# Two attention layers over 16 samples on one core: another order of work on GpSimd, ScalarE, VectorE and TensorE

### What is the reference?

```python
# layer 0, per sample
g_x = g_w @ ctx + g_b; theta_x = theta_w @ x + theta_b; phi_x = phi_w @ ctx + phi_b
W = theta_x.T @ phi_x / 512
x1 = batchnorm(w_w @ (W @ g_x.T).T + w_b) + x
# layer 1, per sample: 16 heads of 32
a = layer_norm(ctx) * gamma + beta
Q, K, V = x1 @ Wq.T, a @ Wk.T, a @ Wv.T
attn = softmax(Q @ K.T * 32 ** -0.5 + mask)
out = x1 + tanh(gate) * ((attn @ V) @ Wo.T)
```

### What does the change do?

GpSimd cuts ctx before the low part of x. In the first turn the ctx parts are cut on VectorE among the maxima, the second half of the K moves goes from ScalarE to GpSimd, ten of the 24 V passes go among the scores, and wo is cut later. TensorE does score 0 ahead of the last group of weighted values. VectorE evicts phi and g one maximum earlier each. The exp/ln table load moves into the first turn. In the last turn half of the output projection goes behind transposed scores 13 and 14.

```diff
@@ GpSimd
-                    elif half == 1:
+                    elif half == 1 and cb is not None:
                         after(pool, k_moved[0], nb, 4)
...
                     cut_low(2)
+                    for j in range(4):
+                        k_move(1, j)
+                    after(pool, k_moved[1], nb, 4)
                     make_rstd(pb)
+                    x_high(pb)
+                    x_low(pb)
                     cut_low(3)
...
-                if pb is not None:
+                if pb is not None and cb is not None:
                     x_high(pb)
-                    x_low(pb)
                     c_high(pb)
                     c_low(pb)
+                    x_low(pb)
+                if pb is not None:
                     phi_g_parts(pb)
@@ ScalarE
-            act.preload_act_table_set("natural_log_exp_and_others")
...
                         cut_high(1)
                         cut_high(2)
+                        act.preload_act_table_set("natural_log_exp_and_others")
...
-                    if not attends:
-                        for j in range(4):
-                            k_move(1, j)
...
-                    if not attends:
-                        cut_high(3)
-                        values(0)
-                        values(1)
                     for n in range(8):
                         exp_sums(n)
-                        if attends and n == 3:
+                        if n == 3:
                             values(0)
+                        if not attends and n == 4:
+                            cut_high(3)
                     log_sums(0)
-                    if attends:
-                        values(1)
+                    values(1)
@@ VectorE
+            def c_high(s):
+                after(dve, V_full, s, 0)
+                dve.tensor_copy(cs[:, 0, :], cin[:, :, :].rearrange("p k n -> p (k n)")).then_inc(cH_done[0], 1)
+
+            def c_low(s):
+                after(dve, cH_done, s, 1)
+                dve.tensor_tensor(cs[:, 1, :], cin[:, :, :].rearrange("p k n -> p (k n)"),
+                                  cs[:, 0, :].bitcast(F32), ALU.subtract).then_inc(cL_done[0], 1)
...
+                if pb is not None and not attends:
+                    stats(pb)
+                    normalise(pb)
+                if projects:
+                    maximum(0)
+                    maximum(1)
                     if attends:
                         q_move(1, 2)
                         q_move(1, 3)
-                if pb is not None and not attends:
-                    stats(pb)
-                    normalise(pb)
-                if projects:
-                    maximum(0)
-                    maximum(1)
                 if attends:
                     out_low(1)
                 if projects:
-                    for n in range(2, 9):
+                    for n in range(2, 7):
                         maximum(n)
+                if pb is not None and not attends:
+                    c_high(pb)
+                if projects:
+                    maximum(7)
+                if pb is not None and not attends:
+                    c_low(pb)
+                if projects:
+                    maximum(8)
...
                     shifts(nb, 0)
+                if pb is not None:
+                    phi_g_out(pb, 0)
+                if projects:
                     maximum(11)
                 if pb is not None:
-                    phi_g_out(pb, 0)
+                    phi_g_out(pb, 1)
                 if projects:
                     maximum(12)
                     shift_rows(nb, 0)
-                if pb is not None:
-                    phi_g_out(pb, 1)
@@ TensorE
+                    if not projects and k in (13, 14):
+                        o_matmuls(12 * (k - 13), 12 * (k - 13) + 6)
...
-                    v_matmuls(0, 4 if attends else 24)
-                if attends and projects:
-                    attend(G - 1)
+                    v_matmuls(0, 4 if attends else 14)
 
                 for n in range(H if projects else 0):
                     scores(n)
+                    if attends and n == 0:
+                        attend(G - 1)
                     if attends and n < 5:
                         v_matmuls(4 * n + 4, 4 * n + 8)
+                    if not attends and n < 5:
+                        v_matmuls(2 * n + 14, 2 * n + 16)
...
-                    for half in range(2):
-                        for i in range(KC):
-                            o_matmuls(12 * i + 6 * half, 12 * i + 6 * half + 6)
+                    for i in range(KC):
+                        o_matmuls(12 * i + 6, 12 * i + 12)
```

More of the change, by code:

```diff
@@ L932, in turn @@
                     q_low(1)
-                    if attends:
-                        q_move(1, 2)
-                        q_move(1, 3)
                 if pb is not None and not attends:
@@ L941, in turn @@
                     maximum(1)
+                    if attends:
+                        q_move(1, 2)
+                        q_move(1, 3)
                 if attends:
@@ L956, in turn @@
                     shifts(nb, 0)
-                    maximum(11)
                 if pb is not None:
@@ L960, in turn @@
                 if projects:
-                    maximum(12)
-                    shift_rows(nb, 0)
+                    maximum(11)
                 if pb is not None:
@@ L965, in turn @@
                 if projects:
+                    maximum(12)
+                    shift_rows(nb, 0)
                     maximum(13)
```

### What does the profiler show before the change?

The page is one execution under the profiler, slowest core; times in us unless marked ns, Lnnn a source line. Parts: engine busy times, 40 slices in busy tenths (PEclk is TensorE's granted clock), DMA queues, the critical chain, the costliest instruction groups (busy, mean ns, idle before and its releaser), DMA issues.

```text
span 800.0 us, 17363 instructions
## 1 busy us (share of the span) xinstructions
PE 750.5 (94%) x5482; PEld 644.2 (81%) x5482; DVE 527.3 (66%) x1007; ACT 591.6 (74%) x1661; POOL 365.4 (46%) x270
## 2 busy tenths in 40 slices
PE   7958999999999999999999999999999999999987
PEld 7947888788888878888787888878888887888875
DVE  6656675686767667575776767668566766857371
ACT  6775786867768676776768778676777768678793
POOL 1463562745346264543736356264543736355310
PEclk9968999999999999999999999999999999999998
DMA  7530423224131331513224141332413233141220
GB/s 246 134 80 29 106 64 93 61 68 118 54 99 34 111 74 58 128 53 80 53 80 105 54 106 35 109 69 64 122 54 83 50 94 91 54 118 41 59 77 28
DMA packets 33686, 64.72 MB, mean 81 GB/s; under 512 B 7410, under 2 KB 9090, under 8 KB 31618
## 3 DMA queue, kind: packets, MB, share of 16 engines
q1 hardware_dynamic: 33666, 64.46, 29.7%
HBM read 21.90 MB, written 8.40 MB: 38 GB/s over the span
## 4 chain that ended last, share of the span: by engine, by line
PE 73%; POOL 10%; issue 7%; ACT 6%; DVE 3%; DMA 1%; ACTq 0%; DVEq 0%; SPq 0%; POOLq 0%
PE D L997 22%; PE C L997 20%; PE ST L1160 7%; PE PV L1185 6%; PE E L997 6%; POOL gp L407 5%; PE ST L1122 3%; PE D L1122 3%; POOL gp L403 3%; PE PV L1053 3%; PE C L1004 2%; ACT pt L537 2%; DVE pg L729 1%; ACT xs L568 1%; ACT D L549 1%
## 5 line engine op out<-in xcount | busy, mean ns | idle before, releaser
L429 POOL TENSOR_TENSOR kst<-ks,zero 32x512 fp32r<-32x512 f32 x120 | 124.7, 1039 | 167.8 <-PE ST L1160 156.1
L537 ACT ACTIVATE pt<-ST 128x512 f32<-128x512 f32 x248 | 139.6, 598 | 76.9 <-PE ST L1160 73.5
L549 ACT ACTIVATE ST<-ST,nmx 128x256 f32<-128x256 f32 x256 | 114.7, 454 | 35.9 <-DVE nmx L887 35.9
L549 ACT ACTIVATE D<-D,nmx 128x256 f32<-128x256 f32 x256 | 115.9, 465 | 20.5 <-DVE nmx L887 20.5
L887 DVE TENSOR_REDUCE nmx<-D 128x2 f32<-128x512 f32 x128 | 86.2, 684 | 46.5 <-PE D L1122 46.5
L887 DVE TENSOR_REDUCE nmx<-ST 128x2 f32<-128x512 f32 x128 | 86.5, 685 | 29.5 <-PE ST L1122 29.2
L997 PE MATMUL C<-wv,cs 128*128 128x512 f32 x384 | 104.0, 395 | 0.0
L1160 PE MATMUL ST<-qst,kst 99*128 99x256 f32 x496 | 101.1, 298 | 3.0 <-issue 1.5
L997 PE MATMUL D<-xs,wq 128*128 128x256 f32 x768 | 101.4, 282 | 0.0
L997 PE MATMUL D<-cs,wk 128*128 128x256 f32 x768 | 100.2, 281 | 0.0
L997 PE MATMUL E<-wo,os_ 128*128 128x512 f32 x360 | 99.2, 397 | 0.4 <-DVE res L898 0.4
(11 more groups left out here) (135 smaller groups left out, 1369.9 us busy)
## 6 DMA issues: line engine op xcount, KB each, us to landing
cin<-ctx SPq DMA_DIRECT2D x16, 512.0 KB, 3.5
xin<-x SPq DMA_DIRECT2D x16, 512.0 KB, 3.7
kst<-ks SPq DMA_DIRECT2D x128, 64.0 KB
kst<-kst SPq DMA_DIRECT2D x32, 256.0 KB
qst<-gp SPq DMA_DIRECT2D x128, 64.0 KB
qst<-qst SPq DMA_DIRECT2D x32, 256.0 KB
out<-res SPq DMA_DIRECT2D x15, 512.0 KB, 3.0
pt<-wkT SPq DMA_DIRECT2D x1, 1024.0 KB, 7.1
```

Of the source, the lines that this page charges most:

```text
L429: pool.tensor_tensor(kst[0:DH, n:n + 2, :], ks[DH * j:DH * j + DH, 0, 2 * half:2 * half + 2, :].bitcast(F32), zero[DH * j:DH * j + DH, :]. ...
L537: act.activation(pt[:, k % 8, :], TB[k % len(TB)][:, :], ACT.Exp).then_inc(exp_done[0], 1)
L549: last = act.activation(half_bank, half_bank, ACT.Exp, bias=nmx[:, t, n:n + 1], accum_out=esum[:, t, n:n + 1])
```

### How fast was the old version?

| | |
|---|---|
| time, median of 3 | 802.52 us |
| the profiled execution, its span | 801.81 us, 800.0 us |
| TensorE matmul, weight load busy | 750.5 us (94%), 644.2 us (81%) |
| ScalarE, VectorE, GpSimd busy | 591.6, 527.3, 365.4 us |
| mean granted TensorE clock | 0.963 |
| phi and g matmuls, 384 of 256 columns, mean of one | 332 ns |
| Q matmuls, 768 of 256 columns, mean of one | 282 ns |
| last output projection in the chain, from 791.08 us | 24 matmuls, 5.72 us |

### What was expected?

TensorE was taken as the bound. 2.9 us a turn times 14 gave 41 us; with about 6 for the first sample, 2.5 at the end and 1 or nothing, 50; less 4 for new waits, 756 us, range 747 to 773.

### Did it help?

The edit saved 2.4% of the run time.

The changed kernel takes 783.4 us (median of four, 781.24 to 784.03) against 802.72 us (four, 801.82 to 803.25): a ratio of 0.9756, 95% interval 0.9735 to 0.9777. The profiled execution took 784.03 us with a span of 782.3 us and a mean granted clock of 0.991, up from 0.963. It is faster by 19 us where 46 were forecast, and lies above the range of 747 to 773 us.

The account below looks back on a forecast made before the run.

Parts of the forecast that it names:

- The wait for ctx: TensorE before the phi and g products: of 1.65 us a turn, 1.4 goes and some 0.25 stays.
- The 0.2 us at the M product: TensorE's wait before the M product goes, 0.2 us a turn, as phi and g reach GpSimd over 2 us earlier.
- The clock: TensorE's granted clock, 0.97 over seven turns, becomes nearly 1.00 without the ctx wait: about 1.3 us a turn.
- I leave 4 for new small waits: Whole kernel: 4 us set against the summed gain of 50 us for new small waits, giving 756 us.
- The rival: VectorE's phi and g evictions delay maxima and exponentials; TensorE waits for banks, clock falls: 1 us a turn, 816 us; slower 0.03.
- Score 0 ahead of the weighted values: TensorE's score ahead of the weighted values: together with the table load, 1 us gained or nothing.
- The first sample: First sample: ctx cut on VectorE, K moves off ScalarE, V among scores, later wo cut; stage ends about 6 us earlier.
- the table load: Exp/ln table load: together with the score ahead of the weighted values, 1 us gained or nothing.
- The end: Last stage: half of the 5.72 us of output matmuls moves into ScalarE-bound idle time, gaining 2.5 us.

### Why was the prediction wrong?

The main cause of the 19 us gained is GpSimd's cut of ctx ahead of x's low part. With that swap as the only change the kernel took 773.95 us, TensorE's wait for ctx fell from 1.65 us a turn to 0.36 or less, and the clock no longer fell behind it.

The main cause of the 27 us that did not come: in each turn VectorE's two Q moves (copies of Q rows, 32 x 512 each) were put behind the second maximum, where one of them runs beside GpSimd's cut of x and is held until that ends, 2.11 us instead of 0.41. Maximum 2 comes late, ScalarE idles 2.9 us, the scores wait for banks, and the turn loses again what the earlier cut of ctx had won. With GpSimd's cut of x held back until the Q moves were done, and no order changed, a middle turn fell from 46.7 to 45.5 us and the kernel from 783.4 to 770.5 us; with the weighted values ahead of score 0 as well it took 760.9 us.

**The wait for ctx: right, down to what is left of it.** The forecast was that 1.4 of 1.65 us go and 0.25 us stays, since ctx may not be cut before V is done. With the Q moves and the weighted values back in their old places and ctx cut first, the wait was 5.0 us in 14 times, 0.36 us each. The 0.2 us at the M product went too. In the changed kernel itself nothing of the wait shows, as the scores are late by more.

**The clock: right mechanism, a term that was too large.** I forecast 1.3 us a turn from the mean granted clock of 0.97 over the first seven turns. Turns with and without a fall, 48.1 and 46.5 us, give the price directly. In those seven turns it was 8.9 us, which is 1.3 each; but six of them had a fall, and only four of the other seven, so over the 14 turns it was 15.1 us, 1.1 each. Nine of the ten falls began behind the wait for ctx. The tenth lay at the start of the first turn (0.60 granted from 68.79 to 72.50 us, 1.00 from there to the turn's end), behind waits of the first sample, and that one has stayed: the first turn of the changed kernel is slow by 1.75 us (48.46 against 46.71, at 0.95). So 13.3 us came back, 0.95 a turn. That is more than the whole gain of the 14 turns (10.4 us); the waits, taken together, cost 2.9 us more than before. With ctx ahead of x's low part as the only change, all but the first of the 14 turns were at a clock of 1.00: the wait was what the clock fell on in the others. Why it did not fall in four turns of before that had the same wait stays open. The Trainium skill, page "TensorE: Matmul & The Clock Gate", section "HAM oscillation — how this bites in real kernels", tells of a kernel in which a wait in each iteration makes the array start cold again; the trace agrees in kind, with 0.66 granted in the 5 us behind such a wait, though not in every turn.

**The step that failed: "I leave 4 for new small waits", with a sum of 1.4 + 0.2 + 1.3 = 2.9 us a turn.** The sum took the rest of the turn as it was. I read the diff on VectorE for the evictions of phi and g and for the first sample, and passed over the two lines that move `q_move` behind the maxima, and the place of score 0. The new waits made the turn 1.64 us longer (46.71 us against 45.07 with the Q moves and score 0 back in their old places), 23 us in 14 turns, and not 4. The Q moves are the larger part: put back alone they brought the kernel to 767.57 us and the turn to 45.53 us.

**The rival: right shape, wrong carrier.** As the strongest way to the other side I named maxima late, exponentials late, TensorE waiting for banks, and the clock falling there instead; I put it on the earlier evictions of phi and g. They do the opposite. With them and the cut of ctx first, the turn was 45.07 us; with the cut of ctx first and the evictions in their old place it was 45.77 us. So the earlier evictions gain 0.70 us a turn. Nor did the clock fall behind the new waits: 13 of 14 turns of the changed kernel are at 1.00. The turn of 45.07 us is 0.4 us above the 44.7 that my sum gives (666.29 / 14 = 47.59, less 2.9), more than half of it the clock term.

**Score 0 ahead of the weighted values: counted as 1 us or nothing.** It is a loss of 0.46 us a turn once the Q moves are out of the way (767.57 us with it, 759.74 without), and nothing can be seen of it while one of them is held (783.4 and 784.9 us).

**The first sample: right.** The forecast was 6 us and up to 1 for the table load. From the first to the second M product the time fell by 5.7 us (51.63 to 45.91). The second M product comes 8.3 us earlier (68.79 to 60.51), but the other 2.6 us lie ahead of the first M product (17.16 and 14.60), and a kernel whose code up to that point is that of before reached it at 14.85 us: some 2.3 us are luck of the execution that was profiled. Between 40 and 60 us TensorE is busy 14.94 us at 0.88 instead of 11.15 at 0.70. How the gain splits between ctx on VectorE, the K moves, V among the scores and wo was not tried; the swap of ctx and x's low part alone, which shortens GpSimd's way here too, gave 2.3 us between the two M products (49.37 us).

**The end: missed.** Half of the output projection was to hide in idle time of TensorE, 2.5 us. From the last log sums to the end the time is 21.55 us after 21.80, a gain of 0.25, and that at a granted clock of 0.92 where it had been 0.82. The trace shows two waits that took it: TensorE runs the products between transposed scores 13, 14 and 15, where it waits 0.84 us for the low part of the weighted values and makes the last exponentials wait; and at the end it stands 1.50 us for the low part of the last group, a time the first twelve products had covered. (Timeline of TensorE, the changed kernel.)

```profile
769.08 1.67 PE L1014 MATMUL C<-wo,os_ 128*128 128x512 f32 x6 [0.84 <-DVE os_ L822]
770.59 0.40 PE L1177 MATMUL D<-qst,kst 99*128 99x256 f32 x2
770.83 1.55 PE L1014 MATMUL C<-wo,os_ 128*128 128x512 f32 x6
772.22 0.40 PE L1177 MATMUL D<-qst,kst 99*128 99x256 f32 x2
...
775.98 3.03 PE L1014 MATMUL C<-wo,os_ 128*128 128x512 f32 x12 [1.50 <-DVE os_ L822]
```

This end was not run by itself, and the same stage varies with the clock: in the traces of the five other kernels that have the new end it took from 21.4 us at a granted clock of 0.91 to 26.5 us at 0.73. The stretch ahead of it, from the last M product to the log sums, lost 1.1 us (43.14 to 44.28 us). That is not shown to come from the change: the kernel with the swap of ctx alone, whose order there is that of before, has 44.15 us.

### What carries over to other kernels?

Read every line that moves in a diff against the engine's timeline, also those the description does not mention: an instruction that sat in idle time and is put behind work others wait for can cost what it takes there. Here a pair of copies cost over a microsecond a turn in such a place while it took 2.56 us, and nothing that could be seen once it took 0.86. So ask of each overlap of a VectorE copy with GpSimd work how long the copy takes with and without it; a single wait on the engine with slack can be worth more than any order. And price a low clock by whole turns with and without the fall, and count the turns that had it over the whole run, not over a part.

### What did the runs show of the hardware?

- A VectorE copy of 32 x 512 elements from SBUF to SBUF took 0.41 us alone and 2.11 us when GpSimd's cut of x (1.89 us) started 0.06 us before it; with GpSimd held back all 30 took 0.414 to 0.420 us. The last turn of the changed kernel that projects has no cut of x, and there the two took 0.87 us together in the same late place. In the kernel before they took 0.87 and 1.17 us beside GpSimd's K moves of 1.03 us, so they had been held there all along, where it did no harm. GpSimd's instruction was 1.89 us in either case. The Trainium skill, page "SBUF — State Buffer", section "Who interferes with whom", says that VectorE copies in a two-port mode and GpSimd exclude each other for whole instructions; the traces agree, since the long copy ends 0.3 us after GpSimd's instruction. By the same section VectorE's reductions never contend on this chip; here all 256 maxima took 0.67 to 0.70 us, before and after.
- In the kernel before, a wait of 1.7 us for ctx stood in each of 13 turns, and in nine of them the granted clock fell 0.2 to 1.2 us after the wait had ended. In the 13 turns behind the first, no single wait of TensorE was longer than 0.95 us in the changed kernel and the six others, and there the clock did not fall.
- The turn of the changed kernel is 1.66 us longer than that of the kernel with the Q moves and score 0 in their old places (46.73 and 45.07 us, both at a clock of 1.00), and 0.96 us of it stands in TensorE's busy time (45.58 and 44.62 us): the wait rows of that turn (1.2 us) give less than what was lost.
